# 8-wide attention heads: norms two groups ahead, K copied one quarter at a time, biases as three bfloat16 parts, values zeroed by DMA

## What was changed

The norm of an 8-wide stage runs two groups ahead: its statistics are taken in step 4 of group t for group t+2 and applied in step 7, and GpSimd's order of work follows. The turned rows, the projections of Q and K move one step earlier; the four copies of K are spread over four steps, one each, and in the plain stage VectorE writes them. The five bias rows are loaded to all partitions, split once by GpSimd into three bfloat16 parts on partitions 0, 64 and 96, and added by one bfloat16 product that picks these partitions; layer 2, whose row was zero, has no such product. The tiles of values become lasting ones that DMAs zero in the first stage. At the start of an 8-wide stage the norm comes ahead of the router's preparation.

```diff
+class Biases:
+    def __init__(self, nc, ctx, S, count):
...
+    def split_pool(self, nc, pool):
+        whole, rest, parts = self.whole, self.rest, self.parts
+        nc.gpsimd.memset(self.pick[:, :], 0.0).then_inc(self.step.sem, 1)
+        pool.wait_ge(self.step.sem, self.step.at(0, 1))
+        for p in (0, 64, 96):
+            nc.gpsimd.memset(self.pick[p:p + 1, :], 1.0).then_inc(self.step.sem, 1)
+        pool.wait_ge(self.step.sem, self.step.at(0, 4))
+        nc.gpsimd.tensor_copy(parts[:, :], whole[:, :]).then_inc(self.step.sem, 1)
...
+        nc.gpsimd.tensor_tensor(rest[64:, :], whole[64:, :], parts[64:, :], ALU.subtract).then_inc(self.step.sem, 1)
...
+        nc.gpsimd.tensor_copy(parts[64:, :], rest[64:, :]).then_inc(self.step.sem, 1)
...
+        nc.gpsimd.tensor_tensor(rest[96:, :], rest[96:, :], parts[96:, :], ALU.subtract).then_inc(self.step.sem, 1)
...
+        nc.gpsimd.tensor_copy(parts[96:, :], rest[96:, :]).then_inc(self.step.sem, 1)
+        pool.wait_ge(self.step.sem, self.step.at(0, 9))
+
+    def add_pe(self, nc, bank, k):
+        row = self.parts[:, k * D:(k + 1) * D].unsqueeze(1).to_broadcast([P, GB, D])
+        nc.tensor.matmul(bank[:, :], self.pick[:, :], row, start=True, stop=False, skip_group_check=True)
...
 attention64: GpSimd, before the first norm
+                if bias is not None:
+                    c.biases.split_pool(nc, pool)
...
 attention64: project_out
-                        nc.tensor.matmul(acc[:, :], ones_like(c, bias_row), bias_row, start=True, stop=False,
-                                         skip_group_check=True)
+                    if q == 0 and bias is not None:
+                        if first:
+                            pe.wait_ge(c.biases.step.sem, c.biases.step.at(0, 9))
+                        c.biases.add_pe(nc, acc, bias)
...
 attention8
+    keys_by_dve = rel_bias is None
-    STATS, APPLY, NORM, QUERIES, KEYS, VALUES = 0, 1, 1, 2, 3, 6
+    NORM, QUERIES, KEYS, VALUES, STATS, APPLY = 0, 1, 2, 6, 4, 7
...
 GpSimd
-                nc.gpsimd.memset(Ox[:, :, :, :], 0.0)
-                nc.gpsimd.memset(Vx[:, :, :, :, :], 0.0).then_inc(zeros_set.sem, 1)
-                route.begin_pool(nc, pool)
                 nx.rstd_pool(nc, pool, 0, c.minus_half)
...
+                nx.rstd_pool(nc, pool, 1, c.minus_half)
+                route.begin_pool(nc, pool)
+                for t in range(NG + 1):
+                    if t > 0:
+                        if not route.soft:
+                            route.fill_pool(nc, pool, c, t - 1, (x_updated.sem, x_updated.at(t - 1)))
+                        route.rstd_pool(nc, pool, t - 1, c.minus_half)
+                    if t + 1 < NG and mask_row is not None:
...
                     if t + 1 < NG:
-                        nx.rstd_pool(nc, pool, t + 1, c.minus_half)
...
+                        nx.rstd_pool(nc, pool, t + 2, c.minus_half)
                     if t > 0:
-                        send(t - 1)
-                send(NG - 1)
+                        route.scatter_pool(nc, pool, t - 1)
...
 TensorE
                 def project_v(t, u):
-                    pe.wait_ge(k_copied.sem, k_copied.at(t, 2))
-                    nc.tensor.matmul(pj[:, :], ones_like(c, bv_row), bv_row, start=True, stop=False,
-                                     skip_group_check=True)
+                    pe.wait_ge(k_copied.sem, k_copied.at(t, NR))
+                    c.biases.add_pe(nc, pj, bv)
...
                     if b == 0:
-                        pe.wait_ge(k_copied.sem, k_copied.at(t, rr + 1))
+                        pe.wait_ge(k_copied.sem, k_copied.at(t, 2 * rr + 2))
...
-                    nc.tensor.matmul(ob[:, :], ones_like(c, bo_row), bo_row, start=True, stop=False,
-                                     skip_group_check=True)
+                    c.biases.add_pe(nc, ob, bo)
...
                         if p == NORM and not last:
+                            pe.wait_ge(v_taken.sem, v_taken.at(t))
                             nx.turn_pe(nc, pe, t + 1, pj, c.ident[:, :])
...
 ScalarE (masked stage)
-                        for rr in range(2):
-                            if p == KEYS + 1 + rr and not last:
-                                copy_k(t + 1, 1 - u, rr)
+                            elif KEYS < p <= KEYS + 3 and not last and not keys_by_dve:
+                                copy_k(t + 1, 1 - u, p - KEYS - 1)
+                            if half == 0 and p == KEYS + 4 and not last and not keys_by_dve:
+                                copy_k(t + 1, 1 - u, 3)
...
 VectorE
+                def copy_k(t, u, r):
+                    dve.wait_ge(k_ready.sem, k_ready.at(t))
+                    nc.vector.tensor_scalar(Kx[:, u, r, :], pj[:, :], c.headmask[:, r:r + 1], bks[:, r:r + 1],
+                                            ALU.mult, ALU.add).then_inc(k_copied.sem, 1)
...
                         if p == STATS and not last:
-                            nx.stats_dve(nc, dve, t + 1, x_tile)
+                            nx.stats_dve(nc, dve, t + 2, x_tile)
                         if p == APPLY and not last:
-                            nx.apply_dve(nc, dve, t + 1, x_tile)
+                            nx.apply_dve(nc, dve, t + 2, x_tile)
...
+                        if KEYS < p <= KEYS + 4 and not last and keys_by_dve:
+                            copy_k(t + 1, 1 - u, p - KEYS - 1)
...
 build
+        c.Vx = sb("Vx", [P, UN, GB, HEADS, 56])
+        c.Ox = sb("Ox", [P, UN, GB, 56])
...
-        ] + [(row(k), d["rows"][k:k + 1, :]) for k in range(5)]
+            (c.biases.whole[:, :].rearrange("p (k d) -> p k d", k=5),
+             bass.AP(d["rows"].tensor, 0, [[0, P], [W, 5], [1, D]])),
+        ]
...
+        for t in range(NG):
+            values = c.Vx[:, t // GB, t % GB, :, :].rearrange("p h d -> p (h d)")
+            fill[t].append((values, zeros[:, 0:values.shape[1]]))
+        fill[0].append((c.Ox[:, :, :, :].rearrange("p u b d -> p (u b d)"), zeros[:, 0:UN * GB * 56]))
```

More of the change, by code:

```diff
@@ L71, in finish @@
         sp.wait_ge(self.landed.sem, self.landed.at(0, 16 * len(self.pairs)))
-def ones_like(c, row):
-    p = row.start_partition()
-    return c.ones[p:p + 1, :]
+class Biases:
+    def __init__(self, nc, ctx, S, count):
+        self.count = count
+        self.whole = ctx.enter_context(nc.sbuf_tensor("bias_whole", [P, count * D], F32))
+        self.rest = ctx.enter_context(nc.sbuf_tensor("bias_rest", [P, count * D], F32))
+        self.parts = ctx.enter_context(nc.sbuf_tensor("bias_parts", [P, count * D], BF16))
+        self.pick = ctx.enter_context(nc.sbuf_tensor("bias_pick", [P, P], BF16))
+        self.step = S.new("bias_step", per=9, groups=1)
+    def split_pool(self, nc, pool):
[6 more added lines that the diff above has]
+        nc.gpsimd.tensor_copy(parts[:, :], whole[:, :]).then_inc(self.step.sem, 1)
+        pool.wait_ge(self.step.sem, self.step.at(0, 5))
+        nc.gpsimd.tensor_tensor(rest[64:, :], whole[64:, :], parts[64:, :], ALU.subtract).then_inc(self.step.sem, 1)
+        pool.wait_ge(self.step.sem, self.step.at(0, 6))
+        nc.gpsimd.tensor_copy(parts[64:, :], rest[64:, :]).then_inc(self.step.sem, 1)
+        pool.wait_ge(self.step.sem, self.step.at(0, 7))
+        nc.gpsimd.tensor_tensor(rest[96:, :], rest[96:, :], parts[96:, :], ALU.subtract).then_inc(self.step.sem, 1)
+        pool.wait_ge(self.step.sem, self.step.at(0, 8))
+        nc.gpsimd.tensor_copy(parts[96:, :], rest[96:, :]).then_inc(self.step.sem, 1)
[3 more added lines that the diff above has]
+        nc.tensor.matmul(bank[:, :], self.pick[:, :], row, start=True, stop=False, skip_group_check=True)
 class Norm:
@@ L104, in __init__ @@
         self.out = sb("ln_T", [P, UN, W])
-        self.turned = S.new("ln_turned" + tag, groups=groups)
+        self.turned = S.new("ln_turned" + tag)
     def stats_dve(self, nc, dve, t, src):
@@ L459, in turn_pe, with attention64 @@
         ins.then_inc(self.turned.sem, 1)
-def attention64(nc, c, S, name, NS, wq, wk, wv, wo, masked, affine, gate, bias_row, loads=None, fill=None,
+def attention64(nc, c, S, name, NS, wq, wk, wv, wo, masked, affine, gate, bias=None, loads=None, fill=None,
                 experts=None):
@@ L748, in project_out @@
                     pe.wait_ge(pv_used.sem, pv_used.at(t, q + 1))
-                    if q == 0:
-                        if not first:
-                            pe.wait_ge(x_updated.sem, x_updated.at(t, 0))
-                        nc.tensor.matmul(acc[:, :], ones_like(c, bias_row), bias_row, start=True, stop=False,
-                                         skip_group_check=True)
+                    if q == 0 and not first:
+                        pe.wait_ge(x_updated.sem, x_updated.at(t, 0))
+                    if q == 0 and bias is not None:
+                        if first:
+                            pe.wait_ge(c.biases.step.sem, c.biases.step.at(0, 9))
+                        c.biases.add_pe(nc, acc, bias)
```

(66 more changed lines are left out.)

## The program it belongs to

```python
x = x + tanh(g_xattn[0]) * attention(layernorm(x), ctx, mask0, ..., b_out)              # 64-wide, output bias
x = x + tanh(g_ffn[0])   * ternary_ffn(layernorm(x), ...)
x = x + tanh(g_xattn[1]) * attention(layernorm(x), ctx, mask1, bq, bk, bv, bo, rel_emb) # 8-wide, mask, position bias
x = x + tanh(g_ffn[1])   * top4_of_16_experts(layernorm(x), ...)
x = x + tanh(g_xattn[2]) * latent_attention(ctx, layernorm(x), ...)                     # 64-wide, no bias
x = x + tanh(g_ffn[2])   * ternary_ffn(layernorm(x), ...)
x = x + tanh(g_xattn[3]) * attention(layernorm(x), ctx, bq, bk, bv, bo)                 # 8-wide, plain
x = x + tanh(g_ffn[3])   * top1_of_8_experts(layernorm(x), ...)

# 8-wide attention
Q, K, V = xn @ Wq + bq, ctx @ Wk + bk, ctx @ Wv + bv
out = softmax(Q K^T / sqrt(8) + position_bias, masked) V @ Wo + bo
```

## The kernel as it stood

| what | value |
| --- | --- |
| median of 3 runs | 2926.73 us (2925.42 to 2930.05) |
| profiled execution, its span | 2923.32 us, 2921.5 us |
| TensorE busy | 2461.5 us, 84% of the span |
| VectorE busy | 1844.5 us, 63% |
| ScalarE busy | 1613.9 us, 55% |
| GpSimd busy | 548.6 us, 19% |
| masked 8-wide stage begins | 685.65 us |
| plain 8-wide stage begins | 2471.37 us |

### One profiled run, no edit

The page is one execution under the profiler, slowest core; times in us unless marked ns, Lnnn a source line. Parts: engine busy times, 40 slices in busy tenths (PEclk is TensorE's granted clock), DMA queues, the critical chain, the costliest instruction groups (busy, mean ns, idle before and its releaser), DMA issues. The chain is left out here.

```text
span 2921.5 us, 59953 instructions
## 1 busy us (share of the span) xinstructions
PE 2461.5 (84%) x20898; PEld 1919.7 (66%) x20898; DVE 1844.5 (63%) x5204; ACT 1613.9 (55%) x4751; POOL 548.6 (19%) x551
## 2 busy tenths in 40 slices
PE   6999999656988883999839999999999933888957
PEld 4777777523656563999827777777777822666746
DVE  4777777797877672343326666665665598556644
ACT  4666666455756561444325565565556544677821
POOL 0000000001133333111164213312300001011125
PEclk9999999756989895999969999999999955899979
DMA  6333346000000003777453202213100000000026
GB/s 234 149 149 149 149 179 258 15 0 12 19 28 30 29 28 124 232 216 216 149 157 85 73 9 80 79 56 89 16 1 1 1 1 7 9 25 24 17 77 181
DMA packets 111814, 244.75 MB, mean 84 GB/s; under 512 B 14850, under 2 KB 53537, under 8 KB 111405
## 3 DMA queue, kind: packets, MB, share of 16 engines
q1 hardware_dynamic: 82204, 206.16, 20.0%
q0 software_dynamic: 29328, 34.77, 4.9%
HBM read 97.08 MB, written 144.70 MB: 83 GB/s over the span
## 5 line engine op out<-in xcount | busy, mean ns | idle before, releaser
L925 DVE COPY L_uT<-L_pv 128x256 f32<-128x256 f32 (+1 forms) x384 | 197.1, 513 | 198.3 <-PE L_pv L741 197.7
L729 PEld LDWEIGHTS L_turned<-ident,L_prob 128*128 128x128 f32 x1536 | 185.5, 141 | 185.3 <-issue 169.3
L756 PE MATMUL L_acc<-L_vo,L_uT 128*128 128x128 f32 x2048 | 290.5, 276 | 0.1
L863 ACT COPY L_probT<-L_turned 128x512 f32<-128x512 f32 x384 | 225.6, 587 | 97.1 <-PE L_turned L729 97.0
L704 PE MATMUL L_proj<-L_kvT,near 128*128 128x512 f32 x512 | 275.0, 619 | 4.3 <-ACT L_QT L847 2.1
L920 DVE TENSOR_TENSOR L_prob<-L_prob,L_rs 128x512 f32<-128x512 f32 x384 | 265.7, 692 | 13.2
L913 DVE TENSOR_REDUCE L_mn<-L_scores 128x2 f32<-128x512 f32 x256 | 175.6, 686 | 144.9 <-PE L_scores L718 144.0
L756 PEld LDWEIGHTS L_acc<-L_vo,L_uT 128*128 128x128 f32 x2048 | 258.2, 192 | 12.5 <-issue 12.1
L1647 ACT COPY L_probT<-L_turned 128x512 f32<-128x512 f32 x256 | 153.5, 600 | 171.6 <-PE L_turned L1540 170.8
L857 ACT ACTIVATE L_prob<-L_scores,L_mn 128x256 f32<-128x256 f32 x512 | 241.0, 483 | 13.0 <-DVE L_mn L913 13.0
L729 PE MATMUL L_turned<-ident,L_prob 128*128 128x128 f32 x1536 | 235.4, 276 | 2.5 <-DVE L_prob L920 2.5
(11 more groups left out here) (387 smaller groups left out, 5273.4 us busy)
## 6 DMA issues: line engine op xcount, KB each, us to landing
moe_rows_out<-zeros SPq DMA_DIRECT2D x8, 5376.0 KB, 27.9
moe_rows_in<-zeros SPq DMA_DIRECT2D x8, 4608.0 KB, 15.3
top_rows_in<-zeros SPq DMA_DIRECT2D x8, 4352.0 KB, 14.9
L1f_w_up<-in_L_w SPq DMA_DIRECT2D x79, 256.0 KB, 2.9
L1f_w_dn<-in_L_w SPq DMA_DIRECT2D x79, 256.0 KB, 3.4
L1f_xs<-moe_rows_in SPq DMA_DIRECT2D x79, 144.0 KB, 2.2
moe_rows_out<-L1f_ys POOLq DMA_DIRECT2D x79, 128.0 KB, 3.4
L3f_xs<-top_rows_in SPq DMA_DIRECT2D x23, 272.0 KB, 2.7
```

Of the source, the lines that this page charges most:

```text
L729: ins = nc.tensor.transpose(pt[:, i * P:(i + 1) * P], prob[:, q % 4, i * P:(i + 1) * P], c.ident[:, :])
L756: ins = nc.tensor.matmul(acc[:, b * P:(b + 1) * P], uT[:, q % 4, i, :], vo[:, 2 * m + h, :], start=False, stop=m == M - 1 and h == 1, skip ...
L863: nc.scalar.copy(probT[:, q % 2, :], pt[:, :]).then_inc(turned_used.sem, 1)
L925: nc.vector.tensor_copy(uT[:, q % 4, :, :].rearrange("p b k -> p (b k)"), po[:, 0:TU * P])\
```

## Expected

The prediction took TensorE to set the pace in all four attention stages, so its own work and waits count. Terms summed as -25 -38 -11 +21 +4 = -49 us, giving 2878 us, range 2848 to 2902.

## Timing with the edit

The kernel now needs 1.8% less time.

The changed kernel takes 2872.52 us (2867.18 to 2878.28, median of 4 runs) against 2926.95 us of the kernel before in the same comparison: a ratio of 0.9819 with a 95% interval of 0.9803 to 0.9834, so 54 us less. The prediction was 2878 us. The profiled execution took 2877.21 us, 46 us less than that of before, so the traces account for 46 of the 54 us. The four runs of the changed kernel lie 11 us apart; a difference of a few us between two traces is within that.

What follows compares the result with a forecast made beforehand.

Steps and rivals of the forecast that it cites:

- The norm's wait: Masked 8-wide stage: TensorE's 27.8 us idle before turning normed rows nearly all goes, 3 us kept: -25 us.
- The rival: Norm's wait only moves to router's scale, late K copies cost 4 us in 14 groups: about 2938 us; slower: 0.03.
- the 3 us that the prediction kept for it: Masked 8-wide stage: 3 us of wait kept, as scatters end just before the router's scale is wanted in step 3.
- The biases: Attention stages: 40 bfloat16 bias products save about 0.73 us each, eight zero rows of the third stage 1.12 each: -38 us.
- The late copies of K: 8-wide stages: fourth copy of K in step 6 delays TensorE's second scores, 1.5 us in 14 groups: +21 us.
- The starts of the two 8-wide stages: Start of either 8-wide stage: early DMA zeroing replaces a 6.07 us memset, norm precedes router's preparation: about -11 us for both.
- The split of the biases: Kernel's start: GpSimd splits the biases ahead of the first norm, seven or so short operations: about +4 us.

## Afterwards

### Why the prediction held, and where its terms were off

The main cause: in the masked 8-wide stage TensorE no longer waits for the norm. The changed kernel is 54.4 us faster, and with the norms two groups ahead as the only change the kernel was already 38.0 us faster (2886.81 against 2924.85 us). TensorE's wait of 27.8 us ahead of turning the normed rows fell to 0.0 in both. The predicted time, 2878 us, is 5 us from the measured 2872.5, and it is that close in part by luck: the wait was worth 11 us more than was put for it, while 18 us that the earlier steps of the turning and the projections cost, and 4 us at the kernel's start, were not counted.

- **The norm's wait, put at 25 us, was worth 36.5 us in its stage.** The mechanism was right: GpSimd issued the scatters of the group before and only then computed the norm's scale. The term counted only the idle time. Behind such a wait TensorE worked on at a granted clock of 0.50 and then 0.79 for 8 us, so the stretch between the stage's first and last output product fell from 324.8 to 288.3 us with the norms alone: 27.1 us of idle time, and 9.4 us by which the same products went faster. The Trainium skill, page "TensorE: Matmul & The Clock Gate", section "HAM oscillation — how this bites in real kernels", has idle stretches between bursts of products bring the clock to half; the trace agrees, with 0.50 beside the idle 4 us.
- **The rival, that the wait would only move to the router's scale, fell.** TensorE's wait for the router's rows was 17.1 us before and 18.8 us after, of which 15.6 and 14.6 us came behind the last group. The rest grew from 1.5 to 4.2 us, about the 3 us that the prediction kept for it.
- **The biases, put at 38 us, were near in sum and wrong for where it counts.** A product fell from twice 640 ns to once 389 ns. With the biases alone the kernel was 31.1 us faster, with a start some 9 us later. The masked stage gained nothing between its first and last output product, as TensorE's wait for the norm there grew to 38.9 us. The plain stage gained 23.7 us up to its experts, 14.7 of them between its first and seventh output product, where its 16 products save about 11.7 us, an estimate by 0.73 us each; the rest came with a higher granted clock (0.89 rather than 0.78 between the first turning and the first output product), and why it was higher is not shown. In the changed kernel a masked group that nothing else disturbs still takes 41.84 us (41.86 before), though TensorE is busy 38.33 us in it rather than 40.06. With the whole change but K and Q copied as before, the masked stretch is 279.2 us, against 288.3 us with the norms alone: there the saving does come out.
- **The late copies of K, put at 21 us, cost 17 us in all, most of it in the plain stage.** With the four copies written in pairs by ScalarE again, in steps 3 and 4, the time fell from about 2872 to 2854.81 us. The waits that went were 11.2 us in the plain and 12.7 us in the masked stage, near the 1.5 us a group that was estimated, but the masked stage gained only 2.8 us between its first and last output product; the plain one gained 14.2 us between its first and seventh. There VectorE had written the copies, so whether the late step or the engine cost that time is not shown.
- **Missed altogether: turning and projections one step early, 18 us.** Q is now copied in step 2, where VectorE first finishes a tile and updates x, and TensorE waits for Q: in the plain stage 12.8 us, 3.0 before. With the turning and the projections back in steps 1 to 3, and the pairs of copies one step later with them, the time fell by another 17.9 us to 2836.95 us, and the wait in the plain stage to 3.6 us. This run moves the three steps together, so it does not say how much the wait for Q took by itself.
- **The starts of the two 8-wide stages, put at 11 us, gave 13 at the first turning.** It comes 3.8 us after the plain stage's start rather than 11.5, and 6.8 us after the masked stage's rather than 11.9. At the first output product 10.2 us were gained in the plain stage and only 0.7 in the masked one. No run makes this part of the change alone.
- **The split of the biases, put at 4 us, took 4.7; the kernel's start came 9.2 us later.** The load of the rows to all partitions ended the loads 4.4 us later (17.43 against 13.03 us), which was not counted; the split then puts the first scale 8.3 us behind the loads rather than 3.6. Its two subtractions of 640 columns took 1.40 and 1.39 us. The Trainium skill, page "GPSIMD Engine Reference", section "Elementwise — side-by-side cycle accounting", gives about 2.6 cycles an element for such an operation of two inputs; an estimate from that page and its 1.2 GHz is 1.39 us, and the trace agrees.

So the plain stage, where TensorE did not wait for the norm between its output products, shows the price: 9.3 us more between its first and seventh output product (229.8 to 239.1), although its bias products alone make it 14.7 us faster. Without the new places of K and Q the whole change is worth 88 us, not 54 (2836.95 against 2924.85 us).

### What to carry to other kernels

Where an engine in the middle of a chain issues a long row of transfers, let what it computes for the next group stand a group ahead; such a wait cost TensorE its length here (27.1 us) and then another 9.4 us of work at the lower clock. Moving evictions to another step or another engine cost time here, 17 and 18 us: look first at what stands before such an eviction in that engine's fixed order, and at what waits for its last part. A saving in work on the busiest engine can vanish whole into a wait in one stage, as the bias products' did in the masked one, and come out in another, so count it by stage.

### Of the hardware, not expected

A short wait can be enough to lower TensorE's granted clock. In the plain stage of the changed kernel TensorE was busy throughout from 2485 to 2495 us at a granted clock of 1.00, and then waited 1.93 us for Q. Stretches of 2 us in the changed kernel:

```profile
2493.00:2495.00 2.00, 2.00 (x36) 1.50 (x25) 1.52 (x3) 2.00 (x7) 0.00 (x0) 1.00 0.00 0
2495.00:2497.00 2.00, 0.07 (x3) 0.04 (x1) 2.00 (x6) 0.64 (x3) 0.74 (x2) 1.00 0.00 0
2497.00:2499.00 2.00, 2.00 (x3) 0.86 (x4) 1.92 (x12) 0.00 (x0) 0.66 (x1) 0.51 0.03 8
2499.00:2501.00 2.00, 2.00 (x37) 1.51 (x35) 2.00 (x6) 1.10 (x4) 0.36 (x1) 0.64 0.00 0
2501.00:2503.00 2.00, 2.00 (x30) 1.62 (x23) 0.33 (x2) 1.75 (x7) 0.00 (x0) 1.00 0.00 0
```

The two halves of the projection that followed took 2.02 us. In the next group the same wait, 1.93 us again, left the clock at 1.00, and the projection took 1.10 us:

```profile
2496.99 2.02 PE L1523 MATMUL L_proj<-L_ctxT,near 128*128 128x512 f32 x2 [1.93 <-DVE L_QT L1734]
...
2535.58 1.10 PE L1523 MATMUL L_proj<-L_ctxT,near 128*128 128x512 f32 x2 [1.93 <-DVE L_QT L1734]
```

So the price of one and the same wait differs from group to group. And a memset on GpSimd can hold up VectorE for its whole length: in the plain stage two scalings of 2 and 4 columns took 6.01 and 5.88 us beside a memset of 6.07 us, and 0.23 and 0.22 us without it.
